# The fourth sum of pairs of each tile: VectorE or GpSimd

## What was changed

The sum of the fourth head (n = 3) is issued by GpSimd at the head of its work on a tile, with a semaphore of its own; VectorE does three. The wait for the transfer that reads the fourth sum's buffer moves along, and ScalarE's two waits are split by head.

```diff
         def copy_sims(act, t):
             act.wait_ge(q["sim_ps"], t + 1)
             if t >= 2:
-                act.wait_ge(q["pair_ready"], PH * (t - 1))
+                act.wait_ge(q["pair_ready"], (PH - 1) * (t - 1))
+                act.wait_ge(q["last_pair_ready"], t - 1)
...
+                def last_pair_sums(t):
+
+                    n = PH - 1
+                    pool.wait_ge(q["sims_ready"], t + 1)
+                    if t:
+                        pool.wait_ge(q["high_done"], 16 * t)
+                    pool.tensor_tensor(pair[:, n, :, :],
+                                       sims[:, t % 2, 0, n, 0:XR].unsqueeze(2).to_broadcast([128, XR, NK]),
+                                       sims[:, t % 2, 1, n, :].unsqueeze(1).to_broadcast([128, XR, NK]),
+                                       ALU.add).then_inc(q["last_pair_ready"], 1)
+
...
                 for t in range(-1, NB):
+                    if t >= 0:
+                        last_pair_sums(t)
                     if 0 <= t < NB - 1:
                         add_heads(t, 0, q["low_done"])
                         add_heads(t, 1, q["high_done"])
...
-                    if t and n == 3:
-                        dve.wait_ge(q["high_done"], 16 * t)
                     dve.tensor_tensor(pair[:, n, :, :],
...
                     if now:
-                        for n in range(PH):
+                        for n in range(PH - 1):
                             pair_sums(t, n)
...
                     act.wait_ge(q["lse_ready"], t + 1)
-                    act.wait_ge(q["pair_ready"], PH * t + n + 1)
+                    if n == PH - 1:
+                        act.wait_ge(q["last_pair_ready"], t + 1)
+                    else:
+                        act.wait_ge(q["pair_ready"], (PH - 1) * t + n + 1)
```

More of the change, by code:

```diff
@@ L191, in vit_tower @@
                    "up_ready silu_ready top_ready grid_ready best_ready rel_ready erel_ready z_ready "
-                   "log_ready lse_ready pair_ready epair_ready picked_ready hid_ready sum_ready rest_ready "
+                   "log_ready lse_ready pair_ready last_pair_ready epair_ready picked_ready hid_ready sum_ready rest_ready "
                    "low_done high_done full_done last_ready coefT_ps wT_ready out_ps res_ready const_ready").split()
```

## The program it belongs to

```python
q = (hidden_states @ Wq).reshape(b, t, 2, H, RET // 2)
sim = jnp.einsum('btphn,hkpn->pbthk', q, keys)
sc, ix = jax.lax.top_k(sim, KPH)
...
all_sc = (sx[..., :, None] + sy[..., None, :]).reshape(b, t, H, KPH * KPH)
...
scores, pk = jax.lax.top_k(all_sc, KPH)
...
w = jnp.einsum('btd,bthkd->bthk', hidden_states, de)
w = jax.nn.silu(w) * jax.nn.softmax(scores, axis=-1)
experts_states = jnp.einsum('bthk,bthkd->btd', w, ue)
```

## Where the time went without the edit

| | before |
|---|---|
| time, median of 3 runs | 672.99 us (669.42 to 675.02) |
| profiled execution: time, span | 668.69 us, 666.7 us |
| TensorE busy | 620.9 us, 93% of the span |
| VectorE busy | 533.4 us, 80% |
| ScalarE busy | 365.8 us, 55% |
| GpSimd busy | 243.0 us, 36% |
| sums of pairs on VectorE (L1234) | 76 times, 88.9 us, mean 1231 ns |
| granted TensorE clock | 0.98 |

### One profiled run, no edit

How to read it: one execution, slowest core, us unless ns; L and a number is a source line. 1 busy time by engine, 2 the same in 40 slices (tenths; PEclk the granted TensorE clock), 3 DMA queues, 4 the chain that set the end, 5 groups by cost and what they waited for, 6 DMA issues and landing times.

```text
span 666.7 us, 15895 instructions
## 1 busy us (share of the span) xinstructions
PE 620.9 (93%) x6024; PEld 551.7 (83%) x6024; DVE 533.4 (80%) x1117; ACT 365.8 (55%) x676; POOL 243.0 (36%) x449
## 2 busy tenths in 40 slices
PE   5699999999999998879789999999999999999946
PEld 4678888888888886669789999999898999999835
DVE  5468888888888888625989888988888888888881
ACT  2234545454545455427866677667766666676720
POOL 1165665666666665800222222221222222221110
PEclk9689999999999999799999999999999999999979
DMA  9492131313131301001555445555566654445510
GB/s 257 133 363 75 49 100 48 96 48 96 48 96 48 96 7 47 8 20 40 103 119 102 104 99 117 111 101 102 100 119 119 119 111 93 98 96 111 112 39 12
DMA packets 28272, 62.69 MB, mean 94 GB/s; under 512 B 4070, under 2 KB 14608, under 8 KB 27520
## 3 DMA queue, kind: packets, MB, share of 16 engines
q0 software_dynamic: 7776, 28.32, 23.0%
q1 hardware_dynamic: 19744, 33.56, 16.0%
q10 hardware_dynamic: 704, 0.19, 0.2%
HBM read 28.87 MB, written 4.85 MB: 51 GB/s over the span
## 4 chain that ended last, share of the span: by engine, by line
PE 34%; DVE 14%; ACT 5%; issue 2%; DVEq 0%; ACTq 0%
PE ps_o L1430 10%; PE ps_o L1407 6%; DVE pair L1234 4%; DVE pair L1247 3%; DVE coef L1247 3%; PE ps_s L213 3%; PE ps_s L215 3%; PE ps_s L214 3%; DVE wT L1278 2%; PE ps_yl L1421 2%; ACT epair L1367 2%; PE ps_yl L214 2%; PE ps_yl L215 2%; PE ps_yl L213 2%; ACT L1384 1%
## 5 line engine op out<-in xcount | busy, mean ns | idle before, releaser
L1178 POOL DMA_DIRECT2D coef<-pair x36 | 31.2, 865 | 203.0 <-DVE pair L1247 167.3
L602 POOL TENSOR_TENSOR diag<-nident,mx 112x448 bf16<-112x448 f32 x88 | 85.1, 990 | 31.3 <-DVE mx L696 31.3
L1234 DVE TENSOR_TENSOR pair<-sims 128x1024 f32<-128x1024 f32 x76 | 88.9, 1231 | 0.0
L1430 PE MATMUL ps_o<-up,wT 128*128 128x256 f32 x304 | 72.0, 391 | 12.6 <-DVE wT L1278 12.6
L1367 ACT ACTIVATE epair<-pair,neg_lse 128x1024 f32<-128x1024 f32 x76 | 81.3, 1140 | 4.4 <-DVE neg_lse L1225 4.4
L1430 PEld LDWEIGHTS ps_o<-up,wT 128*128 128x128 f32 x304 | 57.3, 194 | 22.4 <-DVE wT L1278 14.5
L1407 PE MATMUL ps_o<-wd,hid 128*128 128x256 f32 x304 | 68.9, 379 | 1.3 <-DVE res L1287 1.3
L861 ACT ACTIVATE kT<-ps_x,bk 128x112 f32<-128x112 f32 x44 | 13.2, 350 | 100.3 <-PE ps_x L1004 100.3
L1407 PEld LDWEIGHTS ps_o<-wd,hid 128*128 128x128 f32 x304 | 57.5, 190 | 10.5 <-issue 2.1
L1351 ACT ACTIVATE upp<-ps_s,bu 128x256 f32<-128x256 f32 (+1 forms) x80 | 30.5, 465 | 44.1 <-PE ps_s L215 44.1
L696 DVE TENSOR_REDUCE mx<-ps_s 112x4 f32<-112x448 f32 x88 | 50.0, 612 | 3.1 <-PE ps_s L957 1.9
(11 more groups left out here) (145 smaller groups left out, 1765.1 us busy)
## 6 DMA issues: line engine op xcount, KB each, us to landing
coef<-pair POOLq DMA_DIRECT2D x36, 512.0 KB, 4.5
coef<-coef POOLq DMA_DIRECT2D x18, 512.0 KB, 5.5
xT<-in_xT SPq DMA_DIRECT2D x22, 336.0 KB, 4.5
xin<-in_x SPq DMA_DIRECT2D x22, 336.0 KB, 4.6
hx<-h_dram SPq DMA_DIRECT2D x19, 128.0 KB, 4.8
hr<-h_dram SPq DMA_DIRECT2D x19, 128.0 KB, 4.7
h_dram<-h SPq DMA_DIRECT2D x21, 111.0 KB
out<-res SPq DMA_DIRECT2D x18, 128.0 KB, 1.8
```

Source lines behind the costliest of these rows:

```text
L602: pool.tensor_tensor(diag[0:C, heads, :], nident[:, :].unsqueeze(1).to_broadcast([C, HB, C]), mx[:, heads].unsqueeze(2).to_broadcast([C, H ...
L1178: pool.dma_start(coef[:, t % 2, half, :], pair[:, n, :, :].rearrange("p a b -> p (a b)"), accum_op=ALU.add).then_inc(done, 16)
L1234: dve.tensor_tensor(pair[:, n, :, :], sims[:, t % 2, 0, n, 0:XR].unsqueeze(2).to_broadcast([128, XR, NK]), sims[:, t % 2, 1, n, :].unsquee ...
L1430: i = pe.matmul(ps_out[:, 0:D], wT[:, m, :], up[:, m, :], start=False, stop=m == NE // 128 - 1)
```

## Measured

The edit cost 1.4% of the run time.

With the change the kernel takes 680.92 us (median of 4 runs, 678.57 to 682.91); the kernel before took 671.72 us beside it (median of 4, 669.42 to 675.02). The ratio is 1.014 with a 95% interval of 1.0109 to 1.0171: 1.4% slower.

What follows compares the result with a forecast made beforehand. The prediction took a ring over TensorE, ScalarE and VectorE to bound the second stage's tile, not VectorE's work alone. About 0 x 19 tiles, with a little loss where slack is used up, gave 674 us, range 669 to 686.

Steps and rivals of the forecast that it cites:

- likeliest case: Whole kernel: 674 us predicted, with chance 0.74 of a time within 1% of the kernel before.
- a sum less on VectorE gains nothing in the loop: Second stage: taking 1.15 us a tile off VectorE does not shorten the ring, so the loop's gain is about zero.
- a ring: Second stage: dependent work from VectorE's weights through TensorE's product, ScalarE's SiLU and exponentials to the next weights, about 18.3 us a tile.
- The 1 to 2 us that the last tiles were to give back: Last tiles, with no TensorE work left: a gain of 1 to 2 us in all.
- about 1.57 us of slack: Before zsum in each tile: VectorE could idle 0.42 + 1.15 = 1.57 us.
- GpSimd's sum as 1.4 us: Fourth head's sum on GpSimd, 1024 elements: estimated 0.52 + 4 x 0.21 = 1.4 us.
- VectorE would lose 0.6 to 1.0 of the overlap: VectorE's three sums beside GpSimd's sum: the engines disturb each other, costing VectorE 0.6 to 1.0 of the overlap.
- the 0.9 to 1.4 us made of it: VectorE's loss in a tile from the overlap with GpSimd's sum: 0.9 to 1.4 us, still within 1.57 us.
- The way to slower: GpSimd's sum takes 2.9 us and stops VectorE throughout, 1.3 us beyond slack in 19 tiles: 698 us; slower by over 1%, 0.23.

Runs made afterwards that it cites:

- the strip: The changed kernel with all its waits, but GpSimd's sum cut to 64 of 1024 elements: 669.97 us, ratio 0.9988 to the kernel before.

## Review

### Why the prediction was right in its range and low in its likeliest case

The main cause: GpSimd's sum of 2.21 us starts beside VectorE's first sum of pairs, and VectorE stands still until it is over. VectorE's three sums take 5.6 us or more where four took 4.6, the sum of exponentials behind them (`zsum`) begins 0.5 to 0.95 us later after the start of the sums, a tile takes 18.85 us in place of 18.27, and from the first result to the last it is 328.6 us in place of 320.0.

- **That a sum less on VectorE gains nothing in the loop: right.** The tile's time was set by a ring over TensorE, ScalarE and VectorE, to which the four sums only ran parallel, ending 0.42 us early. With GpSimd's sum cut to a sixteenth the kernel took 669.97 us against 671.0, and VectorE merely waited 1.46 us for the exponential. The 1 to 2 us that the last tiles were to give back were hardly there: from the first result to the last it was 0.4 us less with the strip, and 1.3 us less with the full sum moved to another time.
- **That VectorE would have about 1.57 us of slack: right.** With GpSimd's sum moved to where VectorE does other work, VectorE waited 1.56 us.
- **GpSimd's sum as 1.4 us: the step that failed.** It measured 2.21 us. The estimate was a straight line through 0.52 us for one element and 0.73 us for 256, and the 0.52 us was misread: that instruction starts at 521.94 us, while the record of GpSimd's transfer ahead of it runs to 522.24. The other rows of the trace before show one element at 0.19 us, the same `neg_mean` too, in the first tile, where no transfer stands ahead of it:

```profile
305.88 0.19 POOL L307 TENSOR_TENSOR neg_mean<-mvf,minus_one 128x1 f32<-128x1 f32 x1 [8.06 <-DVE mvf L297]
...
521.38 0.86 POOL L1178 DMA_DIRECT2D coef<-pair  x1 [2.00 <-DVE pair L1267]
...
523.38 0.19 POOL L313 TENSOR_TENSOR shift<-neg_mean,rstdf 128x1 f32<-128x1 f32 x1
```

The line through 0.19 and 0.73 us gives 0.19 + 4 x 0.54 = 2.35 us, more than the slack of 1.57. Measured were 2.21 us in the loop, where the sum starts behind a transfer, and 1.90 us in the first tile, where it does not. Of the Trainium skill, the page "GPSIMD Engine Reference", section 3.1, has GpSimd at 1.96 times VectorE's time for an add of two inputs of 2048 elements; here it is 2.21 against 1.21 us, 1.8 times.
- **That VectorE would lose 0.6 to 1.0 of the overlap: right at its upper end, and a little beyond; the 0.9 to 1.4 us made of it were low, since the duration was.** It lost 2.13 us of 2.21 in the tile that was looked at, and 2.1 to 2.6 us from the third tile to the fifteenth. The 0.6 came from a short case, `grid` 0.26 us longer at 0.4 us of overlapping records:

```profile
541.80 0.73 POOL L1185 TENSOR_TENSOR hxb<-hr,bd 128x256 f32<-128x256 f32 x1
```

The records fit a full stop there too. VectorE's stopped sums end 1.09 us after GpSimd's and need 1.21 us by themselves, so they are under way about 0.12 us before GpSimd's record ends. The loss is then the overlap less 0.12 us: 0.49 us at 0.61 us, where VectorE's sum began late beside an extra GpSimd sum, and about 0.3 us at the 0.41 us of `grid`. Of a short overlap that is a part, of 2.2 us nearly all. Where VectorE's record began up to 0.5 us before GpSimd's, it lost this time as well; why is not shown.
- **The sum.** 2.13 - 1.57 = 0.56 us too late in a tile; from the third tile to the fifteenth a tile took 0.58 us longer. Over all 18 tiles between the first and the last result that would be 10 us; measured were 8.6 us, and in the last four tiles VectorE lost only 1.7 us, little more than the slack. (The mean loss from the third tile to the fifteenth, 5.79 - 3.48 = 2.31 us, would make 0.74 us a tile; why the tile grew by less was not traced.) With the right duration the prediction's own sum, 19 x 0.56 = 10.6 us on top of 671.72, gives about 682 us, where 680.92 was measured.
- **The way to slower, with 2.9 us and a full stop (698 us): right in mechanism, too long in duration.** With 2.35 us for 2.9 the same rival would have lain 15 us above the kernel before, and it should have had more of the chance. No working of the prediction ended between 674 and 698 us, so that 680.92 lies in the range, up to 686 us, is in part luck.

That it is exclusion, and not the handover, was shown from both sides. With all four sums on VectorE and an extra sum of GpSimd's, which no one waits for, in the same place, the kernel took 700.21 us; with the changed kernel's own GpSimd sum moved beside work that, but for `grid`, does not read two SBUF tensors, 672.77 us. Both were measured beside the kernel before at 671.0 us. The Trainium skill, "SBUF — State Buffer", section "Who interferes with whom", says that a VectorE instruction with two SBUF inputs contends with a GpSimd instruction that reads SBUF, and not with one that only writes it, and that the loser fully blocks. The runs agree on each point: four sums took 6.79 us beside a GpSimd sum, and 4.62 us beside a GpSimd fill of as many elements.

### What to carry to other kernels

Before work is moved from VectorE to GpSimd, ask what VectorE does at the moment when GpSimd will do it: beside two-input work in SBUF the move is not parallel, and here cost VectorE 2.1 us to save 1.2. Beside one-input work or work from PSUM the same sum cost VectorE nothing. And ask first whether VectorE's time is what the stage waits for; here taking a sum away gained 1.3 us of 320 in the tiles even where GpSimd did it at a better time, and nothing in the kernel's time. Where a duration is to be drawn from small instructions of a trace, look at what stands ahead of each: one that starts in the shadow of another record shows part of that one's time.

### What the runs showed of the hardware beyond what was expected

- GpSimd's strip of 64 elements took 0.29 us in the first tile, where VectorE was not at its sums, and 1.31 us beside them. It then ended at 529.57 us, when VectorE's first sum, begun at 528.21 us with 1.21 us to do, was just over (529.42), while VectorE's three sums lost only 0.10 us (3.58 against 3.48). So here GpSimd is the one that waits. Which of the two waits is not read from the starts of their records: where the full sum stopped VectorE's first sum, VectorE's record had begun 0.04 to 0.50 us ahead, and the strip waited for VectorE when it began 0.04 to 0.74 us behind. By what it is decided, the runs do not show.
- The first GpSimd instruction behind one of its transfers has a record about 0.3 us longer: 0.52 against 0.19 us for one element, 2.21 against 1.90 us for the sum.
- The stop reaches other two-input work too. In the first tile of the changed kernel GpSimd's sum fell on `grid`, which took 1.89 us in place of 0.42 (timeline, 307 us):

```profile
307.10 1.90 POOL L1194 TENSOR_TENSOR pair<-sims 128x1024 f32<-128x1024 f32 x1
307.40 1.89 DVE L335 TENSOR_TENSOR grid<-top 128x256 f32<-128x256 f32 x1
```
